# Convolution of attention scores in query pairs: four products with combined band matrices per key tile pair in place of six, and the sums around them

**Profiler page.** One profiled execution on the slowest core, in us unless ns is written; L12 is line 12 of the kernel. 1 busy time (PEld: TensorE's weight loads), 2 busy tenths in 40 slices (PEclk: granted clock), 3 DMA queues, 4 the chain that ended last, 5 costly groups with the idle time before them and its releaser, 6 DMA issues.

```text
span 7561.4 us, 118226 instructions
## 1 busy us (share of the span) xinstructions
PE 6868.1 (91%) x42014; PEld 5493.5 (73%) x42014; DVE 4097.3 (54%) x9143; ACT 2909.8 (38%) x7456; POOL 1136.4 (15%) x1187
## 2 busy tenths in 40 slices
PE   6799998999989899998999989899998999989899
PEld 3577687777867677687777867677687777867777
DVE  4555655556455554645556455554645556455555
ACT  1243434344243443534344243443434344243443
POOL 0210302112021210302112021210302102021110
PEclk7799999999999999999999999999999999999999
DMA  3001010010100001010010100001010010100001
GB/s 103 7 5 35 3 30 12 12 31 5 32 7 22 20 5 37 1 31 12 13 30 5 32 7 21 21 5 37 1 29 13 10 32 3 34 7 19 24 5 33
DMA packets 247030, 149.63 MB, mean 20 GB/s; under 512 B 14980, under 2 KB 244228, under 8 KB 246404
## 3 DMA queue, kind: packets, MB, share of 16 engines
q1 hardware_dynamic: 246404, 141.47, 7.3%
HBM read 131.44 MB, written 9.99 MB: 19 GB/s over the span
## 4 chain that ended last, share of the span: by engine, by line
issue 61%; PE 22%; DVE 9%; POOL 5%; ACT 2%; POOLq 0%; DVEq 0%; DMA 0%; SPq 0%; ACTq 0%
PE bank L458 4%; PE bank L469 3%; PE bank L663 2%; POOL e_cols L1461 2%; PE bank L634 2%; DVE h_cols L1250 2%; PE bank L613 2%; PE bank L581 1%; DVE ss L1237 1%; PE bank L620 1%; PE bank L714 1%; POOL rstd L1452 1%; DVE o_cols L1259 1%; PE bank L527 1%; PE bank L393 1%
## 5 line engine op out<-in xcount | busy, mean ns | idle before, releaser
L714 PEld LDWEIGHTS bank<-qk_cols,h_cols 128*128 128x128 f32 x12288 | 1412.0, 191 | 196.3 <-issue 143.6
L824 ACT ACTIVATE e_cols<-e_cols,mx 128x256 f32<-128x256 f32 (+1 forms) x2048 | 860.7, 474 | 1800.5 <-DVE mx L1163 1800.5
L714 PE MATMUL bank<-qk_cols,h_cols 128*128 128x129 f32 x12288 | 1500.1, 278 | 32.6 <-DVE h_cols L1369 12.0
L1161 DVE TENSOR_TENSOR e_cols<-bank,far_m 128x512 f32<-128x512 f32 x512 | 354.3, 692 | 1064.4 <-PE bank L714 1063.4
L1163 DVE TENSOR_REDUCE mx<-e_cols 128x2 f32<-128x512 f32 (+2 forms) x1152 | 736.2, 639 | 39.4
L458 PE MATMUL bank<-w_qkv,F 128*128 128x512 f32 x1536 | 685.8, 596 | 40.5 <-DVE h_cols L1250 31.5
L1452 POOL TENSOR_TENSOR rstd<-rstd,half 128x2 f32<-128x2 f32 x160 | 112.1, 700 | 3704.1 <-DVE rstd L1115 3704.1
L1476 POOL TENSOR_TENSOR h_cols<-h_cols,rotl 128x256 f32<-128x256 f32 x512 | 543.9, 1082 | 827.2 <-DVE h_cols L1250 827.2
L469 PE MATMUL bank<-F,w_w 128*128 128x256 f32 x2816 | 621.0, 379 | 23.3 <-DVE F L1148 23.3
L832 ACT COPY e_cols<-bank 128x512 f32<-128x512 f32 (+1 forms) x1024 | 582.1, 568 | 122.2 <-PE bank L620 106.9
L469 PEld LDWEIGHTS bank<-F,w_w 128*128 128x128 f32 x2816 | 527.1, 189 | 102.6 <-ACT F L815 30.0
(11 more groups left out here) (215 smaller groups left out, 10597.0 us busy)
## 6 DMA issues: line engine op xcount, KB each, us to landing
qk_cols<-tap_rows SPq DMA_DIRECT2D x512, 195.0 KB, 3.2
xin<-in_x SPq DMA_DIRECT2D x17, 512.0 KB, 3.5
out<-y SPq DMA_DIRECT2D x16, 512.0 KB
w_qkv<-in_L_ffn_wqkv SPq DMA_DIRECT2D x2, 1536.0 KB, 9.5
w_w<-in_w1p SPq DMA_DIRECT2D x2, 1408.0 KB, 13.5
ctxT<-in_ctxT SPq DMA_DIRECT2D x16, 154.0 KB, 3.1
tap_rows<-F SPq DMA_DIRECT2D x3, 514.0 KB, 7.3
w_w<-in_w2p SPq DMA_DIRECT2D x2, 768.0 KB, 13.4
```

The source lines that it names most:

```text
L714: last = mm(b[:, i2 * T + lo:i2 * T + lo + P + 1], S0[:, (u + 1) % SR, jt, i2 * P + tap:i2 * P + tap + P], band[:, (u + 1) % BR, tap, jt:j ...
L824: last = f(e, e, ACT.Exp, bias=mx[:, u % ER, g:g + 1])
L1161: tt(e, b[:, 0:groups * width].rearrange("p (g n) -> p g n", g=groups), mask, ALU.add).then_inc(sm_masked, 1)
```

**Starting point.**

| | whole span | 4200 to 4344 us (144 us) |
|---|---|---|
| PE (TensorE) busy | 6868.1 us (91%) | 141.45 us |
| DVE (VectorE) busy | 4097.3 us (54%) | 72.68 us |
| ACT (ScalarE) busy | 2909.8 us (38%) | 44.99 us |
| POOL (GpSimd) busy | 1136.4 us (15%) | 1.70 us |
| granted TensorE clock | 0.955 | 1.00 |
| DMA share | | 0.08 to 0.25 |

**Computes.**

```python
attn = jnp.einsum('bhqd,bhkd->bhqk', q, k) * scale          # B=32, H=16, T=256, hd=16
kernels = jax.nn.softmax(kp.reshape(B, H, K1 * K2), axis=-1).reshape(B * H, 1, 3, 3)
attn0 = jnp.where(mask, 0.0, attn).reshape(1, B * H, T, T)
attn = lax.conv_general_dilated(attn0, kernels, window_strides=(1, 1), padding=((1, 1), (1, 1)),
           feature_group_count=B * H, dimension_numbers=('NCHW', 'OIHW', 'NCHW')).reshape(B, H, T, T)
attn = jnp.where(mask, -jnp.inf, attn)
p = jax.nn.softmax(attn, axis=-1)
out = jnp.einsum('bhqk,bhkd->bhqd', p, v)
```

**Change tried.** The convolution along the queries is computed for pairs of queries. The even and odd queries of a head are separate columns, and for each pair four combinations of the four neighbouring score columns are multiplied by four combined band matrices (the first taps, half the sum of all, half their alternating sum, the last taps, with signs); the two outputs of a pair are the sum and the difference of the middle products, each with an outer product added. A head so has eight matmuls, in two banks (`c3m` for the two middle ones, `c3o` for the two outer ones). GpSimd makes the four combinations (S4) from the masked scores in three operations for each head. ScalarE copies the second middle product out of PSUM; VectorE makes sum and difference, adds the outer products for both outputs in one operation, and adds the mask and takes a minimum in one operation for each output. Scores are carried negated, so the mask has the other sign and the exponentials a scale of -1. VectorE now masks the scores of two heads together, after the addition of the outer products of an odd head. The copy of the outputs of the heads (ZT) puts queries back in order, the bands have four rows, and GpSimd's work for the next step's normalisation moves into its loop over heads.

```diff
+DR = 3
+NW = 4
+HUGE = 3e38
...
-        weight("far_u", [P, 2, T // 4], a["far"].rearrange("(k p) n -> p k n", p=P), I32)
+        weight("far_u", [P, 2, T // 4], a["far"].rearrange("(p e) n -> p e n", p=P), I32)
...
-        band = carve(qk_cols, 4 * NT * P, [P, BR, 3, GW])
+        band = carve(qk_cols, 4 * NT * P, [P, BR, NW, GW])
+        S4 = carve(o_cols, 0, [P, DR, NW, 2, P])
+        third = sb("third", [P, 2, T])
...
-                        b = take(("c3", u + 1), (e3_ready, u + 1))
                         pe.wait_ge(band_in[(u + 1) % BR], due(band_in[(u + 1) % BR], it, (u + 1) // BR))
-                        pe.wait_ge(s0_ready, due(s0_ready, it, u + 1))
-                        for i2 in range(2):
-                            n = 0
-                            for jt in range(2):
-                                for tap in range(3):
-                                    lo = jt * (P - 1)
-                                    last = mm(b[:, i2 * T + lo:i2 * T + lo + P + 1],
-                                              S0[:, (u + 1) % SR, jt, i2 * P + tap:i2 * P + tap + P],
-                                              band[:, (u + 1) % BR, tap, jt:jt + P + 1][:, ::-1],
-                                              start=n == 0, stop=n == 5, skip_group_check=True)
-                                    n += 1
-                        last.then_inc(full_of(("c3", u + 1)), 1)
+                        pe.wait_ge(s4_ready, due(s4_ready, it, u + 1))
+                        for part, read in enumerate((pq_ready, base_ready)):
+                            w = ("c3m", "c3o")[part]
+                            b = take((w, u + 1), (read, u + 1))
+                            for j, n in enumerate(((1, 2), (0, 3))[part]):
+                                for jt in range(2):
+                                    lo = j * T + jt * (P - 1)
+                                    last = mm(b[:, lo:lo + P + 1], S4[:, (u + 1) % DR, n, jt, :], band[:, (u + 1) % BR, n, jt:jt + P + 1][:, ::-1],
+                                              start=j == 0 and jt == 0, stop=j == 1 and jt == 1, skip_group_check=True)
+                            last.then_inc(full_of((w, u + 1)), 1)
...
-                            last = f(e, e, ACT.Exp, bias=mx[:, u % ER, g:g + 1])
+                            last = f(e, e, ACT.Exp, bias=mx[:, u % ER, g:g + 1], scale=sign)
...
-                    copy(ZT[:, n % 2, :], bank_of(key)[:, :]).then_inc(zt_ready, 1)
-
+                    copy(ZT[:, n % 2, :].rearrange("p (a q e) -> p a e q", a=2, e=2), bank_of(key)[:, :].rearrange("p (a e q) -> p a e q", a=2, e=2)).then_inc(zt_ready, 1)
+
+                def second_product(u):
+
+                    act.wait_ge(full_of(("c3m", u)), full_at(("c3m", u), it))
+                    if u >= 2:
+                        act.wait_ge(pq_ready, due(pq_ready, it, u - 2))
+                    copy(third[:, u % 2, :], bank_of(("c3m", u))[:, T:2 * T]).then_inc(third_ready, 1)
+
+                second_product(0)
                 for u in range(len(CONV) + 1):
+                    if u + 1 < len(CONV):
+                        second_product(u + 1)
                     if u < len(CONV):
-                        exponentials(u, u, 2, T, e3_ready, p3_ready)
+                        exponentials(u, u, 2, T, e3_ready, p3_ready, sign=-1.0)
...
-            ts(far[:], W["far_u"][:].bitcast(U8), FAR, None, ALU.mult)
+            ts(far[:], W["far_u"][:].bitcast(U8), -FAR, None, ALU.mult)
...
-            tt(taps[:].rearrange("b (h a) c -> b h (a c)", a=3), kp[:], wide(km[:, 1, :], [B, H, 9], 2), ALU.mult).then_inc(kp_ready, 1)
+            tt(kp[:], kp[:], wide(km[:, 1, :], [B, H, 9], 2), ALU.mult).then_inc(kg_dve, 1)
+            dve.wait_ge(kg_dve, own(kg_dve, it))
+            ts(taps[:, :, 0, :], kp[:, :, 0:3], -1.0, None, ALU.mult)
+            v.tensor_copy(taps[:, :, 3, :], kp[:, :, 6:9])
+            tt(outer[:], kp[:, :, 0:3], kp[:, :, 6:9], ALU.add).then_inc(kg_dve, 1)
+            dve.wait_ge(kg_dve, own(kg_dve, it))
+            tt(taps[:, :, 1, :], outer[:], kp[:, :, 3:6], ALU.add)
+            tt(taps[:, :, 2, :], kp[:, :, 3:6], outer[:], ALU.subtract).then_inc(kg_dve, 1)
+            dve.wait_ge(kg_dve, own(kg_dve, it))
+            ts(taps[:, :, 1, :], taps[:, :, 1, :], -0.5, None, ALU.mult)
+            ts(taps[:, :, 2, :], taps[:, :, 2, :], 0.5, None, ALU.mult).then_inc(kp_ready, 1)
...
+                def kept_scores(n):
+                    dve.wait_ge(full_of(("s3", n)), full_at(("s3", n), it))
+                    b = bank_of(("s3", n))
+                    if n >= SR:
+                        dve.wait_ge(s4_ready, due(s4_ready, it, n - SR))
+                    tt(S0[:, n % SR, :, 1:T + 1], b[:, :].rearrange("p (j i) -> p j i", j=2), keepT[:], ALU.mult).then_inc(s0_ready, 1)
+
                 for u in range(-2, len(CONV)):
-                    if u + 2 < len(CONV):
-                        bb, h = CONV[u + 2]
-                        dve.wait_ge(full_of(("s3", u + 2)), full_at(("s3", u + 2), it))
-                        b = bank_of(("s3", u + 2))
-                        tt(S0[:, (u + 2) % SR, :, 1:T + 1], b[:, :].rearrange("p (j i) -> p j i", j=2), keepT[:], ALU.mult).then_inc(s0_ready, 1)
+                    if u == -2:
+                        kept_scores(0)
+                        kept_scores(1)
                     if 0 <= u + 1 < len(CONV):
-                        dve.wait_ge(full_of(("c3", u + 1)), full_at(("c3", u + 1), it))
-                        b = bank_of(("c3", u + 1))
-                        softmax_input(u + 1, b, 2, T, far[:], e3_ready)
+                        n = u + 1
+                        e = E[:, n % ER, :].rearrange("p (a k) -> p a k", a=2)
+                        dve.wait_ge(full_of(("c3m", n)), full_at(("c3m", n), it))
+                        dve.wait_ge(third_ready, due(third_ready, it, n))
+                        for i, op in enumerate((ALU.add, ALU.subtract)):
+                            last = tt(e[:, i, :], bank_of(("c3m", n))[:, 0:T], third[:, n % 2, :], op)
+                        last.then_inc(pq_ready, 1)
+                        dve.wait_ge(full_of(("c3o", n)), full_at(("c3o", n), it))
+                        dve.wait_ge(pq_ready, due(pq_ready, it, n))
+                        tt(E[:, n % ER, :], E[:, n % ER, :], bank_of(("c3o", n))[:, :], ALU.add).then_inc(base_ready, 1)
+                    if 0 <= u and u % 2 == 0 and u + 2 < len(CONV):
+                        kept_scores(u + 2)
+                        kept_scores(u + 3)
+                    if 0 <= u + 1 < len(CONV):
+                        dve.wait_ge(base_ready, due(base_ready, it, n))
+                        v.memset(fence[:], 0.0)
+                        for i in range(2):
+                            last = v.tensor_tensor_reduce(e[:, i, :], e[:, i, :], far[:, i, :], 1.0, HUGE, ALU.add, ALU.min, mx[:, n % ER, i:i + 1])
+                        last.then_inc(e3_ready, 1)
...
-                pool.wait_ge(x0_var, due(x0_var, it + 1, 0))
-                g.tensor_tensor(rstd[:], rstd[:], half[:, 0:NT], ALU.pow).then_inc(x0_rstd, 1)
-                scale(5, 0)
+                for u in range(len(CONV)):
+
+                    pool.wait_ge(s0_ready, due(s0_ready, it, u))
+                    if u >= DR:
+                        pool.wait_ge(full_of(("c3o", u - DR)), full_at(("c3o", u - DR), it))
+                    s = S0[:, u % SR]
+                    middle, after = (s[:, :, i:i + T].rearrange("p j (q e) -> p j q e", e=2)[:, :, :, 0] for i in (1, 2))
+                    for n, op in ((1, ALU.add), (2, ALU.subtract)):
+                        g.tensor_tensor(S4[:, u % DR, n], after, middle, op)
+                    last = g.tensor_tensor(S4[:, u % DR, 0:4:3].rearrange("p e j q -> p j q e"), s[:, :, 0:T].rearrange("p j (q e) -> p j q e", e=2),
+                                           s[:, :, 2:T + 2].rearrange("p j (q e) -> p j q e", e=2), ALU.subtract)
+                    last.then_inc(s4_ready, 1)
+                    if u == H // 2 + 3:
+                        pool.wait_ge(x0_var, due(x0_var, it + 1, 0))
+                        g.tensor_tensor(rstd[:], rstd[:], half[:, 0:NT], ALU.pow).then_inc(x0_rstd, 1)
+                    if u == H + 10:
+                        scale(5, 0)
                 scale(5, 1)
...
-                    first = it * (NB * H * 3 * ROW) + (bb * H + h) * 3 * ROW
-                    sp.dma_start(band[:, u % BR], bass.AP(rows_d, first, [[1, P], [ROW, 3], [1, GW]])).then_inc(band_in[u % BR], 16)
+                        sp.wait_ge(full_of(("c3o", u - BR)), full_at(("c3o", u - BR), it))
+                    first = it * (NB * H * NW * ROW) + (bb * H + h) * NW * ROW
+                    sp.dma_start(band[:, u % BR], bass.AP(rows_d, first, [[1, P], [ROW, NW], [1, GW]])).then_inc(band_in[u % BR], 16)
```

(23 more changed lines are left out.)

**Outcome.** Run time went up by 9.9%.

The changed kernel takes 8304.14 us (median of 4 runs, 8294.27 to 8335.77) against 7561.52 us: 742.6 us more, a ratio of 1.0988 with a 95% interval of 1.0951 to 1.1025. The forecast was 8290 us.

A forecast was written before the change was run, and what follows sets the result against it. TensorE was taken to bound the convolution before, 8.66 us for two heads. The new chain, 8.3 us plus 3.2 for GpSimd, gave 11.5: 2.84 us more for each of 256 pairs, 727 us, so 8290 us, range 8020 to 8620.

The forecast's parts named there:

- The terms of the rest: Gap ahead of an even head: products and drain 1.2 us, copy 0.37, sums 0.82, addition 0.7, masked scores 0.69, handing over 0.3.
- The rows of the rotary operation: GpSimd's three combinations of a head: up to about 4.3 us, not 2.7, if strided operands cost what these rows show.
- the five terms given for it: TensorE's path to an odd head: products 1.2 us, copy 0.37, exponentials 0.91, transposes 0.5, score products 1.06.
- The rival: GpSimd's combinations overlap VectorE and vanish from the chain, leaving TensorE's floor: 7,150 us; chance of faster 0.07.

**Why the prediction was right, term by term.**

The forecast was 8290 us in a range of 8020 to 8620, slower with a chance of 0.91; measured were 8304.14 us, against 7561.52 us before. The main cause was named: the products of an even head (its matmuls with the band matrices) wait for a serial chain through four engines. VectorE masks the scores of that head only behind the addition for the odd head before it, GpSimd combines them, and only then may TensorE start. With VectorE's masking moved ahead of the sums, and no work changed, the kernel took 7584.57 us: that order alone, with the clock that falls with its wait, is worth 720 of the 742.6 us. With GpSimd's combinations left out and the order kept it took 7558.64 us.

- The forecast began with two steps: that TensorE bounds the convolution before, and that eight products in place of twelve save about 0.9 us a head. Both were right as rows, and the saving was worth nothing on the path. In the changed kernel TensorE stands idle for 600.7 us ahead of its products. Even without combinations the kernel only equals the one before (ratio 1.0002). Two heads took 8.28 us there in steady state, 8.66 us before, and not twice 0.9 us less: TensorE's transposes waited 0.46 us at each head for the exponentials, which stand behind the copy in ScalarE's order. Over all pairs it was 8.73 against 8.80 us, since the later pairs of a step took longer.
- The gap ahead of an even head (from the start of the odd head's products to that of its own) was put at 4.1 us and GpSimd's time. In a steady pair it measured 6.55 us, of which 2.64 us are GpSimd and its hand-over and 3.91 us the rest. The terms of the rest were right to 0.2 us.
- GpSimd's time was sized too large: 3.2 us against 2.6 us. Operands with a stride of two elements cost it no more than whole rows (653 ns for 256 elements, against 726 ns). The rows of the rotary operation (1082 ns), which made the forecast go up from 2.7 us, are of another form. On 256 pairs the 0.6 us make 154 us too much.
- The gap ahead of an odd head was put at 4.2 us, though the five terms given for it add up to 4.04. It is 4.14 us at full clock, but 5.10 us in pairs where TensorE's clock is halved behind its wait, and 4.83 us in the mean of all pairs. The forecast did not have this term. With the wait filled by matmuls on constants the clock was at 1.00 in steady pairs, the mean gap fell to 4.38 us and the kernel took 8181.34 us, so the clock was worth some 120 us.

So the total was nearer than its terms: a term 154 us too large stood against one of some 120 us that was missing. The forecast also took one steady pair for all of them: 8.66 us before and 11.5 us after, 2.84 us more. Over all pairs the means were 8.80 and 11.65 us, 2.85 us more, with the longer pairs in the second half of a step in both. The match to 14 us is therefore partly luck; the direction and the size came from the chain.

The rival, that GpSimd's share vanishes beside VectorE's work and TensorE's floor at about 7,150 us holds, is out in both halves: GpSimd's time was on the path in full, and with it gone the time was 7558.64 us.

What stays open: the best order that was run (masking and exponentials ahead, the two middle combinations signalled ahead of the outer one) took 7525.32 us, while the products saved would give 0.9 us for each of 512 heads, 461 us, of which it has 40. In steady state a pair takes 7.6 us there and waits for VectorE's minimum and ScalarE; in the second half of a step pairs take longer for work of the first sequence. Of a step, the stretch from first to last product is 5.8 us shorter than before (130.6 against 136.4 us), but the rest is 4.1 us longer (322.1 against 318.0 us). How much each wait costs was not separated.

**What to carry to other kernels.**

Fewer products help only if what feeds them is not put on the path: when work moves to another engine, write down the chain from one product to the next through every engine's program order, and see which step could have been made a head earlier. When the chain cannot be broken, signal the part that the next product needs first: sending two of three operations ahead took 463 us off, more than the 1.2 us a pair that it cut, since TensorE's clock stayed up behind most of the shorter waits. And taking one wait away shows the next one close behind it: with the masking moved, two further reorderings gave 8 and 51 us.

**What the runs showed of the hardware.**

TensorE's clock fell to 0.50 (1.2 GHz) for some 3 us behind an idle stretch of about 2.4 us, its wait for GpSimd ahead of an even head, in one pair of heads, and not behind every such stretch. Of the 256 gaps from an even head's products to those of the odd head behind it, the granted clock was under 0.95 in 121 in the changed kernel, in 32 with the wait filled by matmuls on constants, in 33 with the wait cut to 1.21 us by the earlier signal, and in none in the kernel before. The Trainium skill, "TensorE: Matmul & The Clock Gate", section "What's actually happening", has it that the clock follows how busy the engine has been recently; the trace agrees, 0.50 behind the wait and 1.00 with the wait filled, in steady pairs.

VectorE's operation that adds the mask and takes the minimum, with both inputs in SBUF, takes 420 ns in the mean (392.2 us for 1024) with GpSimd's combinations left out, and 539 ns in the changed kernel. There the 544 that began beside no combination took 420 ns too, and the 480 others 0.45 to 0.82 us: each of these ended 0.28 us behind the end of the combination that was running when it began, so it looks held by it and not slowed. The addition with one input in PSUM shows nothing of this: with the masking moved ahead of the sums, 231 additions ran wholly beside combinations and 270 beside none, and both took 688 ns in the mean. The Trainium skill, "GPSIMD Engine Reference", section "Key points", says that GpSimd shares its SBUF interfaces with VectorE and contends with instructions that have two SBUF inputs; these rows agree. The group without combinations, then in the changed kernel, and last the addition with the masking moved ahead:

```profile
L1418 DVE CUSTOM_DVE_ANT_0 e_cols<-e_cols,far_m 128x256 f32<-128x256 f32 x1024 | 392.2, 420 | 11.6
```

```profile
L1418 DVE CUSTOM_DVE_ANT_0 e_cols<-e_cols,far_m 128x256 f32<-128x256 f32 x1024 | 515.0, 539 | 11.6
```

```profile
L1413 DVE TENSOR_TENSOR e_cols<-e_cols,bank 128x512 f32<-128x512 f32 x512 | 352.4, 688 | 73.9 <-PE bank L722 19.3 <-DVE e_cols L1409 7.3
```
